# Second attention: each engine's parts get places of their own in the order, and the rotated query's remainder is made on GpSimd

### What does this kernel compute?

```python
def _L0_attn_b_ref(x, Wqa, Wqb, Wkva, Wkvb, Wout):      # x: 4 x 512 x 256, 16 heads
    q = x @ Wqa @ Wqb                                    # rank 64, then 16 heads x (128 + 64)
    q_nope, q_pe = (q[..., :NOPE], q[..., NOPE:])
    ckv = x @ Wkva
    compressed, k_pe = (ckv[..., :KV_RANK], ckv[..., KV_RANK:])
    kv = compressed @ Wkvb
    k_nope, v = (kv[..., :NOPE], kv[..., NOPE:])
    q_pe = _rope(q_pe); k_pe = _rope(k_pe)
    scores = jnp.einsum('bhnd,bhmd->bhnm', qf, kf) * scale
    scores = jnp.where(causal, scores, jnp.finfo(scores.dtype).min)
    attn = jax.nn.softmax(scores, axis=-1)
    out = jnp.einsum('bhnm,bhmd->bhnd', attn, v)
    return out.reshape(b, n, HEADS * VDIM) @ Wout
x = x + _L0_attn_a_ref(_layernorm(x), ...)
x = x + _L0_ffn_ref(_layernorm(x), ...)
x = x + _L0_attn_b_ref(_layernorm(x), ...)
x = x + _L0_ffn_ref(_layernorm(x), ...)
```

### What does the change do?

The second attention's steps are split by engine: what was one step (scores with maximum and exponential, the normalisation, the transpose with its eviction, the rotation, the values with their eviction) becomes several, each with an offset of its own in the table `SLOT`, counted in score steps from the unit's first score block; the list is then sorted by these places. The remainder of the rotated query (`b_low`) moves from VectorE to GpSimd. The matmul of the values waits for all eight evictions of its pair and the eviction of the values for both halves of the earlier projection, since the evictions and projections may now come in another order. Arithmetic, tiles and buffers stay.

```diff
+SLOT = {
+    "norm": -38.6, "turn": -36.9, "latent": -32.6, "keys": -24.5, "ct": -22.8, "swap": -5.9, "swap_sin": -5.5,
+    "query": -7.0, "cos": -6.0, "q_sum": -4.95, "high": -3.0, "low": -1.5, "scores": (0.0, 0.0, 0.0, 0.0),
+    "max": (0.7, -0.1, 0.4, 0.0), "exp": (1.1, 0.5, 1.0, 0.4), "inverse": (3.2, 1.6, 2.2, 2.4),
+    "scale": (4.7, 2.6, 2.7, 2.2), "turnp": (6.2, 6.4, 8.0, 5.0), "pt": (6.1, 6.2, 8.1, 6.3), "values": 15.9,
+    "u_hi": 16.0, "u_lo": 16.3, "out": (22.1, 26.2), "x": (22.6, 26.8),
+}
...
-    def query(n):
-        do("b_query", n)
-        after(1, "b_rotate", n)
-        after(2, "b_high", n)
-        after(3, "b_low", n)
...
-            t = TPB * n + i - 6
-            if 0 <= t < TPB * UNITS_B:
-                do("b_turnp", *divmod(t, TPB))
-            flush()
-            if n < UNITS_B:
-                do("b_scores", n, i)
-            if todo:
-                do("b_normalise", *todo.pop())
-            if n < UNITS_B:
-                todo.append((n, i))
-            if i == 1 and n + 2 < UNITS_B:
-                if n % 2 == 0:
-                    swapped(n // 2 + 1)
-                query(n + 2)
...
+    for n in range(UNITS_B):
+        t = TPB * n
+        for part in ("query", "cos", "q_sum", "high", "low"):
+            at(t + SLOT[part], "b_" + part, n)
         for i in range(TPB):
...
+            for part in ("scores", "max", "exp", "inverse", "scale", "turnp", "pt"):
+                at(t + i + SLOT[part][i], "b_" + part, n, i)
...
+    for _, step in sorted(events, key=lambda event: event[0]):
+        do(*step)
...
-                    q.wait_ge(*b_pt.after(2 * p + 1, TPB - 1))
+                    for n in (2 * p, 2 * p + 1):
+                        for i in range(TPB):
+                            q.wait_ge(*b_pt.after(n, i))
...
-                elif step == "b_low":
-                    (n,) = k
-                    q.wait_ge(*bq_high.after(n))
-                    remainder(BQ_lo[:, n % 3, :], qr[:, n % 3, :], BQ_hi[:, n % 3, :]).then_inc(bq_low.next(n), 1)
...
+                elif step == "b_low":
+                    (n,) = k
+                    q.wait_ge(*bq_high.after(n))
+                    q.wait_ge(*full_rows)
+                    e.tensor_tensor(BQ_lo[:, n % 3, :], qr[:, n % 3, :], BQ_hi[:, n % 3, :].bitcast(F32),
+                                    ALU.subtract).then_inc(bq_low.next(n), 1)
+                    full_rows = bq_low.after(n)
```

More of the change, by code:

```diff
@@ L217, in plan @@
     do("rstd", 0, NT)
[L219 to L238, removed]
@@ L240, in query @@
-    def query(n):
-        do("b_query", n)
-        after(1, "b_rotate", n)
-        after(2, "b_high", n)
-        after(3, "b_low", n)
[L246 to L250, removed]
-    flush()
[L252 to L266, removed]
-        for i in range(TPB):
-            t = TPB * n + i - 6
-            if 0 <= t < TPB * UNITS_B:
-                do("b_turnp", *divmod(t, TPB))
-            flush()
-            if n < UNITS_B:
-                do("b_scores", n, i)
-            if todo:
-                do("b_normalise", *todo.pop())
-            if n < UNITS_B:
-                todo.append((n, i))
-            if i == 1 and n + 2 < UNITS_B:
-                if n % 2 == 0:
-                    swapped(n // 2 + 1)
-                query(n + 2)
[L282 to L289, removed]
@@ new lines, in plan, with at @@
+    events = []
+    def at(slot, *step):
+        events.append((slot, step))
+    for b in range(BATCH):
+        t = 4 * PER_B * b
+        at(t + SLOT["norm"], "b_norm", b)
+        for f in range(KT):
+            at(t + SLOT["turn"], "b_turn", b, f)
+        for j in (0, 3):
+            at(t + SLOT["latent"], "b_latent", b, j)
+        for j in (1, 2):
+            at(t + SLOT["latent"] + 4, "b_latent", b, j)
+        for v in range(2):
+            at(t + SLOT["keys"], "b_keys", b, v)
+        at(t + SLOT["ct"], "b_ct", b)
@@ new lines, in plan @@
+    for p in range(PAIRS_B):
+        t = 8 * p
+        for part in ("swap", "swap_sin", "values", "u_hi", "u_lo"):
+            at(t + SLOT[part], "b_" + part, p)
+        for half in range(2):
+            at(t + SLOT["out"][half], "b_out", p, half)
+            at(t + SLOT["x"][half], "b_x", p, half)
+    for n in range(UNITS_B):
+        t = TPB * n
+        for part in ("query", "cos", "q_sum", "high", "low"):
+            at(t + SLOT[part], "b_" + part, n)
+        for i in range(TPB):
+            for part in ("scores", "max", "exp", "inverse", "scale", "turnp", "pt"):
+                at(t + i + SLOT[part][i], "b_" + part, n, i)
@@ L290, in plan @@
+    last = TPB * UNITS_B
+    at(last - 16, "m_logit", 1)
+    at(last - 16, "m_centre", 1)
+    for d in range(1, BATCH):
+        at(last - 52 + 12 * d, "m_keys", 1, d)
+    at(last + 4, "m_split", 1)
+    for _, step in sorted(events, key=lambda event: event[0]):
+        do(*step)
     do("b_end")
@@ L559, in hybrid_program @@
                 v_low.expect(*k)
-            elif step in ("a_scores", "b_scores"):
-                w = step == "b_scores"
-                take((step, *k), ring("s", (0, 1, 2)), exped[w], *k)
+            elif step == "a_scores":
+                take((step, *k), ring("s", (0, 1, 2)), exped[0], *k)
                 for t in (scored, maxed, exped):
[L564 to L568, removed]
+                    t[0].expect(*k)
+            elif step == "a_normalise":
+                inv[0].expect(*k)
+                normed[0].expect(*k)
+            elif step == "b_scores":
+                take((step, *k), ring("s", (0, 1, 2)), exped[1], *k)
+                scored[1].expect(*k)
+            elif step == "b_max":
+                maxed[1].expect(*k)
+            elif step == "b_exp":
+                exped[1].expect(*k)
+            elif step == "b_inverse":
+                inv[1].expect(*k)
+            elif step == "b_scale":
+                if k[1] == 0:
                     first_norm.expect(k[0])
                 else:
-                    normed[w].expect(*k)
+                    normed[1].expect(*k)
             elif step == "a_turnp":
@@ L716, in hybrid_program @@
                 q_made.expect(*k)
-            elif step == "b_rotate":
+            elif step == "b_cos":
                 q_cos.expect(*k)
+            elif step == "b_q_sum":
                 q_sum.expect(*k)
@@ L726, in hybrid_program @@
                 b_turned.expect(*k)
+            elif step == "b_pt":
                 b_pt.expect(*k)
@@ L730, in hybrid_program @@
                 b_valued.expect(*k)
+            elif step == "b_u_hi":
                 u_high.expect(*k)
@@ L1149, in _ @@
                              bank[kb][:, :].rearrange("p (t n) -> p t n", t=2)).then_inc(v_high.next(u, half), 1)
-                elif step in ("a_scores", "b_scores"):
+                elif step in ("a_scores", "b_exp"):
                     n, i = k
-                    w = step == "b_scores"
-                    kb, cols = bank_of[(step, n, i)][0], P * (i + 1)
+                    w = step == "b_exp"
+                    kb, cols = bank_of[("ab"[w] + "_scores", n, i)][0], P * (i + 1)
                     negmax, rowsum, probs = ((a_negmax, a_rowsum, a_probs), (b_negmax, b_rowsum, b_probs))[w]
@@ L1160, in _ @@
                                  accum_out=rowsum[:, n % 8, i:i + 1]).then_inc(exped[w].next(n, i), 1)
-                elif step == "b_normalise" and k[1] == 0:
+                elif step == "b_scale" and k[1] == 0:
                     n, i = k
@@ L1332, in _ @@
                     copy(BQ_hi[:, n % 3, :], qr[:, n % 3, :]).then_inc(bq_high.next(n), 1)
-                elif step == "b_turnp":
+                elif step == "b_pt":
                     n, i = k
-                    kb = bank_of[(step, n, i)][0]
+                    kb = bank_of[("b_turnp", n, i)][0]
                     if n >= 4:
@@ L1340, in _ @@
                          bank[kb][:, 0:P * (i + 1)].rearrange("p (j q) -> p j q", q=P)).then_inc(b_pt.next(n, i), 1)
-                elif step == "b_values":
+                elif step == "b_u_hi":
                     (p,) = k
-                    kb = bank_of[(step, p)][0]
+                    kb = bank_of[("b_values", p)][0]
                     if p >= 2:
-                        q.wait_ge(*bo_made.after(p - 2, 1))
+                        for half in range(2):
+                            q.wait_ge(*bo_made.after(p - 2, half))
                     q.wait_ge(*b_valued.after(p))
@@ L1430, in _ @@
                               V_hi[:, u % 2, tts, :]).then_inc(v_low.next(u, half), 1)
-                elif step in ("a_scores", "b_scores"):
+                elif step in ("a_scores", "b_max"):
                     n, i = k
-                    w = step == "b_scores"
-                    kb, cols = bank_of[(step, n, i)][0], P * (i + 1)
+                    w = step == "b_max"
+                    kb, cols = bank_of[("ab"[w] + "_scores", n, i)][0], P * (i + 1)
```

(8 more changed lines are left out.)

### What did one profiled run look like?

The page is one execution under the profiler, slowest core; times in us unless marked ns, Lnnn a source line. Parts: engine busy times, 40 slices in busy tenths (PEclk is TensorE's granted clock), DMA queues, the critical chain, the costliest instruction groups (busy, mean ns, idle before and its releaser), DMA issues.

```text
span 1397.6 us, 23500 instructions
## 1 busy us (share of the span) xinstructions
PE 1250.7 (89%) x8000; PEld 1082.2 (77%) x8000; DVE 1008.1 (72%) x2884; ACT 885.6 (63%) x2451; POOL 673.8 (48%) x704
## 2 busy tenths in 40 slices
PE   5899999999999999999966756999989989997785
PEld 4789999999999999999866754777777667775784
DVE  5766666666666666667738967788788868885696
ACT  3666666666666666666555415678678768775661
POOL 1734435253443534324437744466556546774453
PEclk8999999999999999999988979999999999999896
DMA  4000000000000000100021120000000000000001
GB/s 138 15 17 1 31 1 31 1 1 31 1 31 1 31 1 1 31 1 1 1 68 38 38 91 1 1 1 1 1 1 1 1 1 2 1 1 1 1 16 46
DMA packets 16631, 23.88 MB, mean 17 GB/s; under 512 B 5888, under 2 KB 13440, under 8 KB 15616
## 3 DMA queue, kind: packets, MB, share of 16 engines
q1 hardware_dynamic: 16512, 22.37, 5.1%
HBM read 20.27 MB, written 2.10 MB: 16 GB/s over the span
## 4 chain that ended last, share of the span: by engine, by line
PE 59%; DVE 22%; ACT 12%; POOL 3%; issue 3%; DMA 0%; POOLq 0%; DVEq 0%; ACTq 0%
PE bank L838 15%; PE bank L839 15%; PE bank L840 15%; PE bank L849 6%; PE bank L1083 4%; ACT b_probs L1158 4%; DVE bank L1437 3%; DVE m_oo L1600 2%; DVE b_qr L1692 2%; DVE stats L1359 2%; DVE b_Ul L1371 1%; DVE OP_lo L1371 1%; ACT b_Qh L1106 1%; PE bank L844 1%; ACT b_PT L1106 1%
## 5 line engine op out<-in xcount | busy, mean ns | idle before, releaser
L1766 POOL TENSOR_TENSOR a_probs<-a_probs,a_rinv 128x128 f32<-128x128 f32 (+3 forms) x256 | 184.7, 722 | 394.4 <-DVE a_rinv L1444 394.3
L1437 DVE CUSTOM_DVE_ANT_0 bank<-bank,mask 128x128 f32<-128x128 f32 (+3 forms) x512 | 249.6, 488 | 9.2 <-PE bank L840 7.2
L1158 ACT ACTIVATE a_probs<-bank,a_negmax 128x128 f32<-128x128 f32 (+3 forms) x256 | 135.4, 529 | 163.2 <-DVE a_negmax L1437 163.2
L1766 POOL TENSOR_TENSOR b_probs<-b_probs,b_rinv 128x256 f32<-128x256 f32 (+2 forms) x192 | 167.1, 877 | 132.3 <-DVE b_rinv L1444 125.8
L1158 ACT ACTIVATE b_probs<-bank,b_negmax 128x128 f32<-128x128 f32 (+3 forms) x256 | 134.9, 527 | 69.2 <-DVE b_negmax L1437 68.6
L849 PE MATMUL bank<-ident_f,b_probs 128*128 128x128 f32 x640 | 118.2, 283 | 20.0 <-ACT b_PT L1106 19.1
L1371 DVE TENSOR_TENSOR a_PTl<-bank,a_PTh 128x384 fp32r<-128x384 f32 (+2 forms) x256 | 115.9, 454 | 9.1 <-ACT a_PTh L1106 0.5
L1106 ACT ACTIVATE a_PTh<-bank 128x384 fp32r<-128x384 f32 (+2 forms) x256 | 105.3, 411 | 26.2 <-PE bank L849 25.7
L1106 ACT ACTIVATE b_PT<-bank 128x128 f32<-128x128 f32 (+3 forms) x256 | 110.9, 434 | 12.0 <-PE bank L849 11.9
L849 PE MATMUL bank<-ident_f,a_probs 128*128 128x128 f32 x640 | 111.7, 273 | 6.7 <-DVE a_PTl L1371 6.6
L1868 POOL TENSOR_TENSOR b_qr<-b_qr,b_qt 64x512 f32<-64x512 f32 x64 | 82.1, 1282 | 61.0 <-DVE b_qr L1692 59.8
(11 more groups left out here) (192 smaller groups left out, 4177.3 us busy)
## 6 DMA issues: line engine op xcount, KB each, us to landing
raw<-wa SPq DMA_DIRECT2D x7, 1024.0 KB, 4.8
X<-x SPq DMA_DIRECT2D x4, 512.0 KB, 7.0
b_wo<-wout_b SPq DMA_DIRECT2D x4, 512.0 KB, 4.5
out<-X SPq DMA_DIRECT2D x16, 128.0 KB, 1.8
raw<-wa SPq DMA_DIRECT2D x4, 256.0 KB, 5.5
b_qbt<-wqb_t SPq DMA_DIRECT2D x8, 128.0 KB, 2.6
b_wqraw<-wqb_pe SPq DMA_DIRECT2D x8, 128.0 KB, 4.7
raw<-wmix SPq DMA_DIRECT2D x2, 384.0 KB, 4.2
```

Of the source, the lines that this page charges most:

```text
L1158: e.activation(probs[:, n % 2, i, 0:cols], bank[kb][:, 0:cols], ACT.Exp, bias=negmax[:, n % 8, i:i + 1], scale=-1.0, accum_out=rowsum[:, n ...
L1437: e.tensor_tensor_reduce(s_ap, s_ap, mask[:, SEQ - cols:SEQ], (-SCALE_A, -1.0)[w], 3.0e38, ALU.add, ALU.min, (a_negmax, b_negmax)[w][:, n ...
L1766: e.tensor_tensor(pr, pr, (a_rinv, b_rinv)[w][:, n % 8, i:i + 1].to_broadcast([P, cols]), ALU.mult).then_inc(normed[w].next(n, i), 1)
```

### How long did it take before?

| | before |
|---|---|
| time, median of 3 runs | 1398.6 us (1398.45 to 1399.16) |
| profiled execution, its time | 1399.35 us |
| span of the profiled execution | 1397.6 us |
| busy, whole span: PE, DVE, ACT, POOL | 89%, 72%, 63%, 48% |
| chain that ended last: PE, DVE, ACT, POOL | 59%, 22%, 12%, 3% |

### What was expected?

TensorE was taken to bound the second attention's long even part. Of its 42 us idle time a bit over half, 24 us, was counted on: 1398.6 - 24 = 1375 us, range 1354 to 1396.

### Faster or slower?

Change in run time: -1.3%.

The kernel takes 1380.89 us (median of 4 runs, 1379.17 to 1381.73) against 1398.53 us before on the same chip: a ratio of 0.9871, with a 95% interval from 0.9856 to 0.9887, or 17.6 us less. The profiled execution took 1381.73 us with a span of 1379.9 us.

What follows compares the result with a forecast made beforehand.

Steps and rivals of the forecast that it cites:

- The bound: In the second attention's long even part TensorE bounds the time, busy 354.69 of 380 us; its instructions stay the same.
- the cause that the sum named: In the second attention, the query's remainder leaving VectorE takes 961 ns out of about 6.8 us per head there.
- Leaving VectorE ... brings maxima and reciprocals earlier: Second attention: without the 961 ns remainder, VectorE delivers earlier what ScalarE awaits 62.1 us and GpSimd 116.6 us.
- The idle time of TensorE, 42 us "and a little more": Most the change can give back: TensorE idle 25.3 us in the 380 us stretch, 16.6 in the 60 after.
- The remainder on GpSimd at 1284 ns: Second attention, per head: the moved remainder was estimated to take GpSimd as long as the rotation's sum, 1284 ns.
- a start that may cost up to 4 us: At the second attention's start, making the first queries only after the first keys may cost up to 4 us.
- about level with TensorE's work: Second attention: GpSimd's work per head would be 5.2 us, below the 6.8 us a head takes, about equalling TensorE's.
- shouldn't be seen: Second attention: the query's chain gets longer, but with places one to two scores steps apart this costs no visible time.
- The strongest way to the other side: Second attention: GpSimd, with five in-order operations per head, delays scores 0.1 to 0.2 us per head; near 1408 us; slower 0.11.

### Why was the prediction right, and where it was not?

**The time and its direction: right.** 1375 us with 1354 to 1396 was predicted; 1380.9 us was measured. The gain is 17.6 us where 24 us were counted on. The bound was right too: TensorE limits the stretch, its instructions stayed the same, and only its idle time, with what the clock lost behind it, could be given back. That the time fell into the range is partly luck: the range held every gain from 2.6 to 44.6 us, and the cause that the sum named brings a loss when it is taken alone.

**The main cause: the order around the next batch item's preparation.** With the new order alone, the remainder left on VectorE, the kernel took 1388.6 us: 10.2 of the 17.6 us. The prediction looked for the gain evenly over all heads. It lies mostly in nine of 31 pairs of heads, those around the three preparations, which went from 149.4 to 132.4 us, and to 138.6 us with the new order alone. With only the five preparation steps put back to their old places the kernel took 1401.7 us, 20.8 us more than the changed kernel, while its even pairs kept 11.46 us. With one of them, the transposes of the normalised input, put right behind the normalisation, it took 1389.8 us, and TensorE had two waits, 9.1 us together, that the changed kernel doesn't have. So the gain doesn't come without the new places of the preparation; whether these places would bring it without the heads' own offsets, no run shows.

**"Leaving VectorE ... brings maxima and reciprocals earlier": the step that failed as a cause.** The waits named there did fall (GpSimd's for the reciprocals from 116.6 to 47.9 us, ScalarE's for the maxima from 62.1 to 18.0 us). But with the remainder moved to GpSimd and nothing else changed they fell as well (to 43.8 and 43.1 us), and the kernel took 1404.8 us, 6.0 us more than before. These were waits of engines that didn't limit. What limits, TensorE's own waits from 860 to 1240 us, rose there from 24.8 to 30.0 us: the normalisation and a sum of the keys, on VectorE, took longer beside GpSimd's added work. On top of the new order the move is worth 7.7 us.

**The idle time of TensorE, 42 us "and a little more": mis-sized.** 16.6 us of it lay from 1240 to 1300 us, and the same work still holds 16.6 us after the change: that stretch is the passage from the attention to the mixer. Of the other 25.3 us 15.2 came back for the same work. The even stretches had little to give: a pair of heads went from 11.79 to 11.46 us.

**What the clock gave back wasn't counted.** The mean granted clock from 860 to 1240 us rose from 0.98 to 1.00. Before the change TensorE ran at 1.2 GHz after a stall at each of the three preparations (at one of them it was busy 2.62 of 5 us, and then 5 us at 1.2 GHz); the changed kernel does so at one of the three (a granted clock of 0.67 from 1020 to 1025 us). By an estimate from the clock of these stretches this is some 5 us of the gain, so the waits alone gave less than the time shows.

**"The remainder on GpSimd at 1284 ns" and "a start that may cost up to 4 us": right.** It took 1287 ns. The first exponential came 4.5 us later. Moving the first queries back ahead of the first keys brought 1.8 us of this back and a time of 1378.5 us; in that trace ScalarE's copy of the first high part still stands behind the keys.

**GpSimd "about level with TensorE's work", and a longer query chain that "shouldn't be seen": both a little off.** GpSimd's sum of 5.2 us per head was right (it took 5.0 us), but by the rows of before TensorE was busy about 6.4 us per head, so GpSimd had room. The longer chain is seen: the scores waited 3.4 us for GpSimd's remainder from 860 to 1240 us, a wait that wasn't there before.

**The strongest way to the other side (GpSimd delays the scores, 1408 us)** did not come with this change. The move alone came near its time, with 1404.8 us, but by another way: TensorE had no wait for GpSimd from 860 to 1240 us there. ScalarE waited 29.3 us for GpSimd's sums, VectorE's steps took longer beside GpSimd, and the last four pairs, where GpSimd also makes the second mixer's keys, took 53.7 us instead of 50.0.

### What carries over to other kernels?

Where engines walk one list in order, find the waits of the engine that limits and ask where in the list they stand: here rare steps (three preparations) held most of what there was to win, and not the loop that fills the profile. Long waits of engines that don't limit are no measure: GpSimd's largest fell from 116.6 to 43.8 us in a kernel that got 6.0 us slower. Taking work to another engine and giving that engine's steps their own places belong together; either is to be judged with the other in place.

### What did the runs show of the hardware?

Three operations of VectorE that read and write SBUF only were held up when GpSimd was at work as they started. An operation of the normalisation (128x256) took 405 to 413 ns in the changed kernel, always with GpSimd idle. In the kernel that has the preparation at its old places, with the normalisation put 1.7 places ahead of its transposes (1399.4 us), ten of twelve took 875 to 1511 ns beside GpSimd's work, and the two behind the end of that work 401 and 403 ns. The query's remainder on VectorE took 671 to 1329 ns before the change, with a median of 1070 ns: 31 of 64 started with GpSimd idle and took at most 693 ns, and the other 33 all ended 545 to 552 ns after the operation of GpSimd that they had met. With the remainder moved and the old order kept, a sum of the keys that met GpSimd's remainder took 1745 to 1747 ns, against 675 and 676 ns before.

It goes the other way too. With the new order and the remainder still on VectorE its median was 685 ns, but then GpSimd's sum paid. Where the remainder started 0.16 us ahead of the sum, it took 681 ns and the sum about 1660 ns (1260 to 1299 ns before the change). Where the sum started 0.02 us ahead, the sum took 1280 ns and the remainder 1809 ns. So a place in the order also decides how long an operation takes, and this kept most of TensorE's wait for the normalisation in the kernel where it stands 1.7 places ahead (6.5 us, against 9.5 us with no such gap).

The Trainium skill, SBUF — State Buffer, section "Who interferes with whom", says that a VectorE instruction with two SBUF inputs, or one in a two-port mode, shares a port pair with GpSimd, and that the one that starts second is held up until the first has ended. The trace agrees: GpSimd's scaling, remainder and sum stood without a break beside the first three of four normalisations that took 4.14 us together instead of 1.38 us. Which of the two conditions applies to the normalisation, no run here shows.

GpSimd took 1277 ns for a sum over 64 partitions and 1287 ns for a difference over 128 partitions, both of 512 columns: between these two the partitions made no difference.
